# Cross-attention and mixture of experts: sums kept in PSUM, longer runs in the transfers, and a reordered start

**Profiler page.** How to read it: one execution, slowest core, us unless ns; L and a number is a source line. 1 busy time by engine, 2 the same in 40 slices (tenths; PEclk the granted TensorE clock), 3 DMA queues, 4 the chain that set the end, 5 groups by cost and what they waited for, 6 DMA issues and landing times.

```text
span 359.1 us, 8226 instructions
## 1 busy us (share of the span) xinstructions
PE 263.8 (73%) x1441; PEld 212.2 (59%) x1442; DVE 269.4 (75%) x654; ACT 168.7 (47%) x407; POOL 165.0 (46%) x163
## 2 busy tenths in 40 slices
PE   0101459967993999999999999989899999983000
PEld 0000246443473888887878888878787878872000
DVE  5799779986643678777678788878787788877952
ACT  1071423510012566666666666667576767752000
POOL 5006420224777777776232211605421411778882
PEclk9999999986797899999999999999999999998555
DMA  7999980001496778789888888989988888996134
GB/s 223 404 428 426 426 347 2 1 0 55 143 332 216 236 238 284 225 309 278 269 252 251 277 271 256 270 269 281 293 240 273 263 255 249 291 274 206 58 100 135
DMA packets 49243, 86.25 MB, mean 240 GB/s; under 512 B 5676, under 2 KB 38220, under 8 KB 47180
## 3 DMA queue, kind: packets, MB, share of 16 engines
q1 hardware_dynamic: 18652, 41.10, 33.4%
q10 hardware_dynamic: 24432, 26.12, 23.5%
q0 software_dynamic: 6144, 18.88, 15.8%
HBM read 46.07 MB, written 40.01 MB: 240 GB/s over the span
## 4 chain that ended last, share of the span: by engine, by line
PE 47%; DMA 16%; issue 8%; ACTq 4%; DVE 4%; POOLq 4%; POOL 3%; ACT 2%; DVEq 0%
PE bank L1142 15%; DMA rows<-xs 13%; PE bank L1181 13%; PE bank L1043 7%; PE bank L1167 4%; PE bank L1136 4%; POOLq L507 2%; ACTq L316 2%; PE bank L1028 2%; DMA ys<-y 2%; POOL xw L511 1%; POOLq L63 1%; DMA xw<-ys,yidx 1%; ACT early_t L622 1%; POOL late L511 1%
## 5 line engine op out<-in xcount | busy, mean ns | idle before, releaser
L1181 PE MATMUL bank<-d_ring,early_c 88*128 x336 | 89.6, 389 | 0.5 <-issue 0.2
L324 DVE TENSOR_TENSOR gu_lo<-early_c,gu_hi 128x704 fp32r<-128x704 f32 x87 | 77.0, 885 | 1.4 <-ACT gu_hi L320 0.6
L495 POOL DMA_INDIRECT xs<-xw,sidx x64 | 65.3, 1020 | 27.5 <-issue 26.9
L320 ACT ACTIVATE gu_hi<-early_c 128x704 fp32r x87 | 68.0, 782 | 6.1 <-issue 6.1
L1181 PEld LDWEIGHTS bank<-d_ring,early_c 88*128 88x128 f32 x336 | 57.8, 190 | 11.9 <-issue 5.5
L969 DVE TENSOR_SCALAR y<-bank,rows 128x256 f32<-128x256 f32 x84 | 40.6, 483 | 29.1 <-PE bank L1181 27.6
L1142 PE MATMUL bank<-gu_hi,r_hi 128*128 128x352 f32 x170 | 62.2, 366 | 0.0
L1142 PE MATMUL bank<-gu_hi,r_lo 128*128 128x352 f32 x170 | 55.3, 325 | 0.0
L1142 PE MATMUL bank<-gu_lo,r_hi 128*128 128x352 f32 x170 | 55.0, 323 | 0.0
L511 POOL DMA_INDIRECT early<-ys,yidx x24 | 27.2, 1133 | 59.5 <-DMA ys<-y 54.4
L612 ACT ACTIVATE early_c<-bank 88x256 f32<-88x256 f32 x84 | 32.0, 381 | 42.3 <-PE bank L1167 36.3
(11 more groups left out here) (218 smaller groups left out, 307.3 us busy)
## 6 DMA issues: line engine op xcount, KB each, us to landing
ys<-late SPq DMA_DIRECT2D x16, 1024.0 KB, 23.6
rows<-xs ACTq DMA_DIRECT2D x89, 160.0 KB
early_c<-w_gu SPq DMA_DIRECT2D x37, 352.0 KB, 4.3
ys<-y ACTq DMA_DIRECT2D x22, 512.0 KB
d_ring<-w_down SPq DMA_DIRECT2D x36, 176.0 KB
xc<-x SPq DMA_DIRECT2D x2, 512.0 KB, 4.0
xc<-ctx_kn SPq DMA_DIRECT2D x1, 1024.0 KB, 9.3
xs<-xw,sidx POOLq DMA_INDIRECT x64
```

Of the source, the lines that this page charges most:

```text
L320: act.activation(gu_hi[:, b:b + 1, :], gu_ring[:, bass.ds(nth % R, 1), :], ACT.Copy).then_inc(ghi_ok, 1)
L324: v.tensor_tensor(gu_lo[:, b:b + 1, :], gu_ring[:, bass.ds(nth % R, 1), :], gu_hi[:, b:b + 1, :].bitcast(fp32), ALU.subtract).then_inc(glo ...
L495: pool.indirect_dma_start(out=xs, out_offset=bass.IndirectOffsetOnAxis(ap=sidx[:, c, at:at + 1], axis=0), in_=xw[:, c, :], in_offset=None, ...
L1181: ins = pe.matmul(OB[b][:, 0:H], iT[:, b, s, :], d_ring[:, place, s, :], start=(s == 0), stop=(s == 1))
```

**Starting point.**

| What | Value |
|---|---|
| Median of three runs | 359.09 us (358.49 to 363.53) |
| The profiled execution, own time | 360.83 us |
| Its span in the trace | 359.1 us |
| Engines busy: PE / VectorE / ScalarE / POOL | 263.8 / 269.4 / 168.7 / 165.0 us |
| DMA packets, bytes | 49,243, 86.25 MB |
| DMA share, 125 to 327 us | 0.84 to 0.89 |
| Row loads on the chain of waits that ended last | 13% of the span |

**Computes.**

```python
def quant_dequant_act_1x128(x):          # weights: the same by 128x128 blocks
    amax = jnp.max(jnp.abs(xb), axis=-1, keepdims=True)
    safe = jnp.maximum(amax, ACT_EPS)
    q = (xb * (FP8_MAX / safe)).astype(jnp.float8_e4m3fn)
    return (q.astype(jnp.float32) * (safe / FP8_MAX)).reshape(E, M, K)
...
x = x + einsum('emk,enk->emn', quant(layernorm(x)), quant(ctx))
h = layernorm(x)
# scores = sigmoid(h @ gate_w.T); best 4 of 8 groups, then 8 of 64 experts
# expert e:  (silu(h @ Wg.T) * (h @ Wu.T)) @ Wd.T * weight   (inner width 176)
x = x + sum_of_8_experts(h) + shared_expert(h)
```

**Modification.** Five things are changed. VectorE normalises all tokens and takes their maxima and scales with the context's maxima in between, and rounds both halves of the context itself, one half after each half of the tokens. `ys` lies in DRAM so that a partition's four rows of a quad are one run of 4 KB; the gather indices are converted by shifts and masks. The down-projection weights lie so that a partition's two rows are one run of 2 KB, padded from 88 to 96 partitions. ScalarE copies the residual into four PSUM banks, and VectorE adds ranks 0 to 6 there, in quarters. The last rank's addition reads PSUM and writes SBUF.

```diff
-            pool.wait_ge(cv_ok, C * KB)
-            pool.wait_ge(cm_ok, 1)
-            pool.tensor_tensor(cv[:, 0:HALF_C], cv[:, 0:HALF_C], cm[:, 0:HALF_C], ALU.add).then_inc(cq_ok, 1)
-            pool.wait_ge(cq_ok, 1)
-            pool.tensor_tensor(cq_flat[:, 0:HALF_C], cv[:, 0:HALF_C], cm[:, 0:HALF_C], ALU.subtract).then_inc(cq_ok, 1)
...
+            norm_rstd(0, C, 1)
+            for c in range(C):
+                step(normalise(ln, x_sb, c))
             v.wait_ge(ld_c, 16)
             v.tensor_reduce(camax[:, :], ...).then_inc(camax_ok, 1)
-            norm_rstd(0, C, 1)
-            for c in range(HC):
-                step(normalise(ln, x_sb, c))
+            settle()
+            ln_seg = ln.rearrange("p c (k m) -> p (c k) m", m=P)
+            step(v.tensor_reduce(amax[:, :], ln_seg, X, ALU.max, apply_absolute_value=True))
             v.wait_ge(camaxT_ok, 1)
...
+            scales(amax[:, :], ACT_EPS, qs, dq, qs_ok)
             v.wait_ge(cbc_ok, 1)
             scales(bank[1][:, 0:C * KB], W_EPS, cqs, cdq, cqs_ok)
...
+                ds, done_half = (slice(0, HALF_C), cq_ok) if h == 0 else (slice(HALF_C, 2 * HALF_C), cq2_ok)
                 if h == 0:
                     v.wait_ge(cv_ok, C * KB)
+                step(magnitude(cm[:, ds], cv[:, ds]))
+                settle()
+                step(v.tensor_tensor(cv[:, ds], cv[:, ds], cm[:, ds], ALU.add))
+                settle()
+                v.tensor_tensor(cq_flat[:, ds], cv[:, ds], cm[:, ds], ALU.subtract).then_inc(done_half, 1)
...
-            eng.dma_start(d_ring[:, r, :, :], w_down[bass.ds(e, 1), :, :].rearrange("a (s p) h -> p (a s) h", p=I0)).then_inc(d_in[r], 16)
+            eng.dma_start(d_ring[:, r, :, :].rearrange("p s h -> p (s h)"), w_down[bass.ds(e, 1), :, :].rearrange("a p n -> (a p) n")).then_inc(d_in[r], 16)
...
-                act.dma_start(ys[bass.ds(quad * QROWS, QROWS), :].rearrange("(r p) h -> p r h", p=P),
-                              y[:, half, :, :].rearrange("p a r h -> p (a r) h")).then_inc(y_st, 16)
+                act.dma_start(ys[bass.ds(quad * QROWS, QROWS), :].rearrange("(p r) h -> p (r h)", p=P),
+                              y[:, half, :, :].rearrange("p a r h -> p (a r h)")).then_inc(y_st, 16)
...
+            step(v.tensor_scalar(in_slot[:, :, :], yidx[:, :, :], P - 1, 2, ALU.bitwise_and, ALU.logical_shift_left))
+            step(v.tensor_scalar(of_quad[:, :, :], yidx[:, :, :], 7, R - 1, ALU.logical_shift_right, ALU.bitwise_and))
+            step(v.tensor_scalar(yidx[:, :, :], yidx[:, :, :], 9, 9, ALU.logical_shift_right, ALU.logical_shift_left))
+            settle()
+            step(v.tensor_tensor(in_slot[:, :, :], in_slot[:, :, :], of_quad[:, :, :], ALU.bitwise_or))
+            settle()
+            v.tensor_tensor(yidx[:, :, :], yidx[:, :, :], in_slot[:, :, :], ALU.bitwise_or).then_inc(home_ok, 1)
...
+        SUMS = XT + IT
...
+            act.wait_ge(sh_fin, C)
+            act.wait_ge(rT_ok, quads * R + 2)
+            act.wait_ge(out_ps, quads * R)
+            for a in range(LAST):
+                act.activation(SUMS[a][:, :], fin[:, a * CL:(a + 1) * CL, :].rearrange("p c h -> p (c h)"), ACT.Copy).then_inc(base_ok, 1)
...
             for k in range(TOPK - 1):
                 v.wait_ge(back_in[k], C * 16)
-                step(v.tensor_tensor(fin[:, :, :], fin[:, :, :], back[k], ALU.add))
-                settle()
+                for a in range(LAST):
+                    if k == 0:
+                        v.wait_ge(base_ok, a + 1)
+                    else:
+                        v.wait_ge(dve, made_by[0] - (LAST - 1))
+                    step(v.tensor_tensor(summed(a), summed(a), back[k][:, a * CL:(a + 1) * CL, :], ALU.add))
+            settle()
             for a in range(LAST):
                 cs = slice(a * CL, (a + 1) * CL)
                 v.wait_ge(final_in[a], CL * 16)
-                v.tensor_tensor(fin[:, cs, :], fin[:, cs, :], back[TOPK - 1][:, cs, :], ALU.add).then_inc(y_sum, 1)
+                v.tensor_tensor(fin[:, cs, :], summed(a), back[TOPK - 1][:, cs, :], ALU.add).then_inc(y_sum, 1)
```

More of the change, by code:

```diff
@@ L28, in xattn_moe_kernel @@
     E = gate_kn.shape[1]
-    I = w_down.shape[1]
-    GU = 2 * I
+    GU = w_gu.shape[2] // (H // 128)
+    I = GU // 2
+    DP = w_down.shape[1]
     C = T // P
@@ L168, in xattn_moe_kernel @@
         yidx = sb("yidx", [P, C, 8], i32)
+        in_slot = sb("in_slot", [P, C, 8], i32)
+        of_quad = sb("of_quad", [P, C, 8], i32)
+        assert (P, R) == (128, 4)
         slot_ge = sb("slot_ge", [E, COLS])
@@ L192, in xattn_moe_kernel @@
         gu_ring = early_c[:, 0:R * KB * GU].rearrange("p (r n) -> p r n", r=R)
-        d_ring = sb("d_ring", [I0, R, 2, H])
+        d_ring = sb("d_ring", [DP, R, 2, H])
         rows = sb("rows", [P, RING, ROW])
@@ L219, in xattn_moe_kernel @@
         camax_ok, camaxT_ok, cmx_v, cmx_ok, cbc_ok = (sem(n) for n in ("camax_ok", "camaxT_ok", "cmx_v", "cmx_ok", "cbc_ok"))
-        cv_ok, cm_ok, cq_ok, t_ok, tx_ok = (sem(n) for n in ("cv_ok", "cm_ok", "cq_ok", "t_ok", "tx_ok"))
+        cv_ok, cq_ok, t_ok, tx_ok = (sem(n) for n in ("cv_ok", "cq_ok", "t_ok", "tx_ok"))
         xq_ok, xqT_ps, xqT_ok, att_ps, att_used = (sem(n) for n in ("xq_ok", "xqT_ps", "xqT_ok", "att_ps", "att_used"))
@@ L247, in xattn_moe_kernel @@
         top_ps, max_ok, max_ps, ranks_ok = (sem(n) for n in ("top_ps", "max_ok", "max_ps", "ranks_ok"))
-        y_sum, done = sem("y_sum"), sem("done")
+        base_ok, y_sum, done = sem("base_ok"), sem("y_sum"), sem("done")
         block = ctx.enter_context(nc.Block())
@@ L527, in _ @@
                                scale=cqs[:, s:s + 1]).then_inc(cv_ok, 1)
-            act.wait_ge(qs_ok, 2)
+            act.wait_ge(qs_ok, 1)
             for s in range(C, C * KB):
@@ L715, in _ @@
             v.tensor_scalar(cdiag[:, :], ident[0:16, 0:16], cmx[:, 0:1], None, ALU.mult).then_inc(cmx_ok, 1)
-            for c in range(HC, C):
-                step(normalise(ln, x_sb, c))
+            settle()
+            scales(amax[:, :], ACT_EPS, qs, dq, qs_ok)
             v.wait_ge(cbc_ok, 1)
             scales(bank[1][:, 0:C * KB], W_EPS, cqs, cdq, cqs_ok)
-            ln_seg = ln.rearrange("p c (k m) -> p (c k) m", m=P)
-            step(v.tensor_reduce(amax[:, :], ln_seg, X, ALU.max, apply_absolute_value=True))
-            settle()
-            scales(amax[:, :], ACT_EPS, qs, dq, qs_ok)
             v.wait_ge(qs_ok, 2)
@@ L740, in _ @@
                 step(magnitude(qm[:, es], qv[:, es]))
-                if h == 0:
-                    v.wait_ge(cv_ok, C * KB)
-                    magnitude(cm, cv).then_inc(cm_ok, 1)
                 settle()
@@ L748, in _ @@
                                 ALU.subtract).then_inc(xq_ok, 1)
[L750 to L753, removed]
+                ds, done_half = (slice(0, HALF_C), cq_ok) if h == 0 else (slice(HALF_C, 2 * HALF_C), cq2_ok)
+                if h == 0:
+                    v.wait_ge(cv_ok, C * KB)
+                step(magnitude(cm[:, ds], cv[:, ds]))
[3 more added lines that the diff above has]
+                v.tensor_tensor(cq_flat[:, ds], cv[:, ds], cm[:, ds], ALU.subtract).then_inc(done_half, 1)
             v.wait_ge(dqq_ok, CPB)
@@ L925, in _ @@
             settle()
-            v.tensor_scalar(yidx[:, :, :], yos8[:, :, :], QROWS - 1.0, None, ALU.add).then_inc(home_ok, 1)
+            step(v.tensor_scalar(yidx[:, :, :], yos8[:, :, :], QROWS - 1.0, None, ALU.add))
+            settle()
[4 more added lines that the diff above has]
+            step(v.tensor_tensor(in_slot[:, :, :], in_slot[:, :, :], of_quad[:, :, :], ALU.bitwise_or))
+            settle()
+            v.tensor_tensor(yidx[:, :, :], yidx[:, :, :], in_slot[:, :, :], ALU.bitwise_or).then_inc(home_ok, 1)
             shared_mult(v, UNITS - 1)
@@ L973, in _, with summed @@
             loop_over_quads(v, quads, quad)
-            v.wait_ge(sh_fin, C)
+            def summed(a):
+                return SUMS[a][:, :].rearrange("p (c h) -> p c h", c=CL)
             for k in range(TOPK - 1):
                 v.wait_ge(back_in[k], C * 16)
-                step(v.tensor_tensor(fin[:, :, :], fin[:, :, :], back[k], ALU.add))
-                settle()
+                for a in range(LAST):
[4 more added lines that the diff above has]
+                    step(v.tensor_tensor(summed(a), summed(a), back[k][:, a * CL:(a + 1) * CL, :], ALU.add))
+            settle()
             for a in range(LAST):
@@ L1003, in _ @@
                 if c < HC:
-                    pe.wait_ge(cq_ok, 2)
+                    pe.wait_ge(cq_ok, 1)
                 else:
@@ L1180, in quad @@
                     for s in range(2):
-                        ins = pe.matmul(OB[b][:, 0:H], iT[:, b, s, :], d_ring[:, place, s, :], start=(s == 0), stop=(s == 1))
+                        ins = pe.matmul(OB[b][:, 0:H], iT[:, b, s, :], d_ring[0:I0, place, s, :], start=(s == 0), stop=(s == 1))
```

(5 more changed lines are left out.)

**After the run.** Run time went down by 3.3%.

The changed kernel takes 349.18 us, the median of four runs (345.62 to 350.73), against 360.3 us before on the same chip (four runs, 358.49 to 363.53). The ratio is 0.9668, with a 95% interval of 0.956 to 0.9776. The profiled execution was the fastest of the four after: 345.62 us, with a span of 343.6 us. The two traces differ by 15.5 us of span, more than the medians by 11.1 us, so a trace alone overstates the gain. Most of the extra is probably in the loop, as will be seen.

A forecast was written before the change was run, and what follows sets the result against it. The prediction took VectorE to bound the front, TensorE (held up by row loads) the loop, and POOL's gathers the tail. Savings of 4, 5 and 4 us from 359 us gave 346 us, range 338 to 353.

The forecast's parts named there:

- the front: Until attention sums start: VectorE rounds POOL's half but loses slowed operations and the wait for the context's load; 4 us saved.
- the loop: Slots paced by TensorE at about 2.27 us: fewer packets and runs shorten row loads, giving back 5 us.
- the tail: After the loop, POOL's gathers last: PSUM sums free seven gathers costing 7 us, VectorE then ends last; 4 us remain.
- The index conversion: New index arithmetic for the gathers, some 1 us, claimed to lie beside shared-expert matmuls.
- The 26.2 us: In the loop, TensorE held up by row loads for 15.2 + 11.0 us, start-up included; 5 us expected back.
- the piece: In the tail, each of 28 PSUM additions at some 0.69 us, 19.3 us in all against 16.2 us before.

**Why the prediction was right, and in which terms it was not.**

The total was right: 346 us forecast with a range of 338 to 353, 349.18 us measured, and faster as forecast. Its three terms were 4 us at the front, 5 us in the loop and 4 us in the tail. With each part put alone into the kernel before, the ratios give 4.7, 0.8 and 7.8 us (intervals 2.3 to 7.2, -0.5 to 2.1 and 5.0 to 10.7). The loop's term was too large and the tail's too small by about as much, so it is partly luck that the total came so close.

**The main cause.** VectorE and POOL no longer hold each other up. At the front VectorE no longer waits out POOL's roundings (a subtraction of 3.25 us became 1.22 us), and at the tail POOL's gathers no longer wait out VectorE's additions (a gather of 2.02 us became 1.01 us). With the sums in PSUM alone the kernel before fell from 359.69 to 354.03 us (ratio 0.9782, 0.9703 to 0.9861); with the new start alone it fell to 354.39 us (ratio 0.9868, 0.9801 to 0.9935). The new layouts alone gave a ratio of 0.9979 (0.9942 to 1.0015), no difference that these runs can tell from none. The product of the three, 0.963, agrees with the ratio of the whole, 0.9668 (0.956 to 0.9776).

**The front: right, in size and in cause.** I had said that the context's second half would end near 36 us instead of 39.07, and that this, with attention sums already waiting there, gives 4 us. It ended at 35.70 us, 3.4 us sooner, and the first routing addition moved from 56.30 to 51.71 us, so that 1.2 us more were won behind that end. A VectorE subtraction of 3.25 us and a mask of 2.83 us beside POOL's rounding became 1.22 and 0.69 us. With VectorE rounding the whole context in the old order, routing began 43.1 us after the context's first reduction, where the old start takes 45.1 us: 2.0 us. With the order alone changed it began at 55.60 us, which lies among the 55.23 to 56.62 us of four traces with the old start. The parts need each other: in the new order with POOL still rounding, VectorE reached the context too early, waited 1.81 us for ScalarE, and was then slowed as before. With VectorE rounding everything, it rounds the tokens' first half in that gap. The two partial changes ran once each, so the split between them is rough.

In the trace before, the subtraction ends at 30.66 us, 1.08 us after POOL's addition ended at 29.58 us. The same subtraction takes 1.23 us when POOL is quiet, so it was not slowed evenly but did most of its work, by these times, after POOL had finished. The Trainium skill (page "SBUF — State Buffer", section "Who interferes with whom") says that VectorE and GpSimd share one pair of SBUF ports, and that it is an exclusive lock; the trace agrees, with those times.

**The index conversion: right.** It was to lie beside the shared expert's matmuls. Its five operations run from 90.75 to 91.67 us, and VectorE then waits for ScalarE until 93.2 us before the last shared product, so they delay nothing there.

**The loop: the step that failed.** The prediction went from fewer packets to shorter row loads, and from those to 5 us. The packets fell as said, a store of y from 512 to 128. But with the layouts alone the kernel took 358.01 us against 359.69 us (ratio 0.9979), and the two hardware queues spent 200.5 us of 16 engines' time in place of 204.3 us, 2% less, for 26% fewer packets. So DMA time here hardly depended on the packets, while the bytes stayed nearly the same (67.22 and 67.81 MB in these queues). The 26.2 us on which the forecast stood were also too large: they add the waits of TensorE's weight loads and of its matmuls, which run at the same time. Together they cover 16.8 us, and 10.5 us of that lies between the first and the last scaled slot. Nor were they a fixed amount. The waits covered 13.1 us with the layouts alone, and between 12.6 and 18.7 us in six traces whose loop code was that of the kernel before. The 9.8 us in the trace of the whole change are from its fastest execution of four; whether the layouts help there, where gathers and start are quicker too, was not tried apart.

**The tail: the mechanism right, the size too small.** I had said that about 7 us of gathers would be freed, but that 28 pieces at 0.69 us would make VectorE last and leave 4 us. VectorE is now last, as said. The term that was mis-sized is the piece: 0.60 us from the start of one to the start of the next, so 28 take 16.9 us, against 16.2 us for seven whole planes, not 19.3 us. I had taken the time of an addition that stands alone, 0.69 us, for one in a row. A piece in a row also lasts 0.69 us, but it waits only for the same quarter of the plane before and starts before the piece ahead of it has ended. With these 2.4 us the forecast of 4 us becomes 6.4 us. The stretch from the last scaled slot to the end fell from 32.5 to 25.9 us, and to 25.7 us with the sums in PSUM alone.

Is it PSUM, or the shorter pieces? With the same quarters added in SBUF the kernel took 357.81 us (ratio 0.9899, 0.9846 to 0.9952): a gather took 1.50 us, between the 2.02 us beside whole planes and the 1.01 us beside sums in PSUM. So adding in quarters accounts for about 3.6 us (1.7 to 5.5), and PSUM for the rest of the 7.8 us (5.0 to 10.7); with intervals as wide as these the split is rough, and the gathers' times are the surer sign. That a gather waits for the end of an addition in progress is argued from its pace, which was one whole-plane addition (2.33 us) or three pieces (1.80 us); the traces show no such wait by name. The same section of the Trainium skill says that an instruction with at most one SBUF input, outside certain faster modes, does not contend with GpSimd. The trace agrees: all gathers beside the PSUM sums took 1.01 or 1.02 us.

**What to carry to other kernels.**

When VectorE and POOL both work on SBUF, look for operations of one shape with two durations, and for a POOL pace that equals the length of VectorE's instructions; move the running sum to PSUM, or give both jobs to one engine, even at the price of more work there. Time a piece in a row by the distance between starts, not by the length of one that stands alone. Before waits of two rows are added, see whether they run at the same time, and before a wait is priced from one trace, see how far it varies between executions of the same code, and do not take a lower packet count for less DMA time: look at the queues' time.

**What was unexpected.**

- Stores in packets four times as long brought next to nothing: 24,432 packets in ScalarE's queue took 23.5% of 359.1 us, and 15,984 packets with the same 26.12 MB took 22.3% of 356.1 us, that is 84.4 and 79.4 us, 6% less for 35% fewer packets.
- The old tail repays a long loop. With whole planes it took 34.0 us after slots of 204.9 us, with 14 of the 64 gathers begun after the last slot, but 27.0 us after slots of 215.3 us, with 10. So part of what a long loop costs comes back behind it.
- The additions did not suffer from the gathers that they held up: pieces of 128x512 started every 0.60 us in SBUF beside gathers of 1.50 us, and every 0.60 us in PSUM beside gathers of 1.01 us.
